# First layer's attention in a four-layer gated cross-attention block: PSUM banks moved from the value product to the scores

**Trace summary.** One profiled execution on the slowest core, in us unless ns is written; L12 is line 12 of the kernel. 1 busy time (PEld: TensorE's weight loads), 2 busy tenths in 40 slices (PEclk: granted clock), 3 DMA queues, 4 the chain that ended last, 5 costly groups with the idle time before them and its releaser, 6 DMA issues. The chain is left out here.

```text
span 2412.3 us, 42076 instructions
## 1 busy us (share of the span) xinstructions
PE 1944.4 (81%) x15713; PEld 1368.7 (57%) x15713; DVE 1597.2 (66%) x3016; ACT 1221.5 (51%) x2058; POOL 917.0 (38%) x892
## 2 busy tenths in 40 slices
PE   3689999999999961599999945069999995975758
PEld 3456656556556540388877832047777883553535
DVE  3677777777877542488877876268878885543445
ACT  0456566556656410377777731047777782221312
POOL 0276575666666600276767620042244200000000
PEclk7799999999999975699999976579999997996979
DMA  1200000000000005645555300654444410004500
GB/s 48 57 13 13 25 13 13 25 13 13 16 10 1 1 1 48 144 114 145 139 135 129 77 1 27 82 149 121 109 104 118 116 30 1 0 28 114 145 5 7
DMA packets 82787, 141.66 MB, mean 59 GB/s; under 512 B 25392, under 2 KB 63368, under 8 KB 77868
## 3 DMA queue, kind: packets, MB, share of 16 engines
q1 hardware_dynamic: 78278, 119.75, 21.7%
q10 hardware_dynamic: 4326, 19.45, 3.1%
HBM read 111.43 MB, written 27.75 MB: 58 GB/s over the span
## 5 line engine op out<-in xcount | busy, mean ns | idle before, releaser
L754 DVE CUSTOM_DVE_ANT_0 attn_prob<-attn_score,attn_bias 100x1444 f32<-100x1444 f32 x256 | 425.4, 1662 | 171.0 <-PE attn_score L593 164.7
L693 ACT ACTIVATE attn_prob<-attn_prob,attn_nmax 100x1444 f32<-100x1444 f32 x256 | 383.8, 1499 | 112.9 <-DVE attn_nmax L754 103.2
L977 POOL TENSOR_TENSOR attn_acc<-attn_acc,attn_z 121x400 f32<-121x400 f32 (+2 forms) x352 | 366.4, 1041 | 71.2 <-ACT attn_z L1136 24.0
L603 PEld LDWEIGHTS attn_ring<-k_ident,attn_prob 100*121 100x121 f32 (+1 forms) x3072 | 364.6, 186 | 24.2 <-issue 1.3
L1129 ACT ACTIVATE attn_z<-attn_score,attn_bias 121x400 f32<-121x400 f32 (+2 forms) x416 | 246.5, 593 | 255.6 <-PE attn_score L1014 252.5
L1014 PE MATMUL attn_score<-attn_Q,attn_kT 128*121 128x400 f32 (+2 forms) x832 | 356.5, 512 | 21.1 <-DVE attn_rm L1188 17.8
L603 PE MATMUL attn_ring<-k_ident,attn_prob 100*121 100x100 f32 (+1 forms) x3072 | 363.1, 268 | 0.0
L1025 PE MATMUL attn_av<-attn_z,attn_V 121*128 121x400 f32 (+2 forms) x832 | 356.6, 514 | 0.0
L1192 DVE SCALAR_TENSOR_TENSOR attn_rm<-attn_score,attn_bias,attn_rm 121x400 f32<-121x400 f32 (+2 forms) x384 | 242.5, 632 | 165.9 <-ACT attn_z L1129 161.6
L593 PE MATMUL attn_score<-attn_stack,attn_Q 72*100 72x512 bf16 (+1 forms) x768 | 212.6, 386 | 43.3 <-DMA attn_stack<-k 38.6
L538 POOL TENSOR_TENSOR attn_pT<-attn_pT,attn_GT 121x400 f32<-121x400 f32 x192 | 197.3, 1042 | 115.8 <-ACT attn_pT L686 115.2
(11 more groups left out here) (440 smaller groups left out, 2695.9 us busy)
## 6 DMA issues: line engine op xcount, KB each, us to landing
attn_stack<-k SPq DMA_DIRECT2D x192, 270.8 KB
k<-attn_kparts SPq DMA_DIRECT2D x16, 1083.0 KB, 4.4
attn_ctxT<-ctxT ACTq DMA_DIRECT2D x14, 722.0 KB, 5.0
attn_kT<-ctxT SPq DMA_DIRECT2D x10, 722.0 KB, 8.5
attn_V<-in_ctx SPq DMA_DIRECT2D x10, 665.5 KB
ctxT<-attn_ctxT SPq DMA_DIRECT2D x8, 722.0 KB, 3.2
attn_ctx<-in_ctx SPq DMA_DIRECT2D x8, 665.5 KB
attn_mask<-in_mask_BxSxS_ik ACTq DMA_DIRECT2D x7, 564.1 KB
```

What stands on the lines that cost most here:

```text
L603: i_ = nc.tensor.transpose(ps[0:kc, x * T:(x + 1) * T], prob[:, s % NP, c0:c0 + kc], ident[0:T, 0:T])
L693: nc.scalar.activation(p, p, ACT.Exp, bias=nmax[:, n % 2, h:h + 1], scale=-1.0, accum_out=den[:, n % 2, h:h + 1]).then_inc(prob_ready, 1)
L754: v.tensor_tensor_reduce(prob[:, s % NP, :], s_ps[0:T, 0:S2], bias[n % 2][:], 1.0, FLT_MAX, ALU.add, ALU.min, nmax[:, n % 2, h:h + 1]).the ...
L977: nc.gpsimd.tensor_tensor(a[0:kc, :], a[0:kc, :], zz[0:kc, c, :], ALU.add).then_inc(summed, 1)
```

**Old kernel.**

| | before |
|---|---|
| median of 3 runs | 2423.31 us (2414.46 to 2432.64) |
| the profiled execution, its time | 2414.07 us |
| the profiled execution, its span | 2412.3 us |
| granted TensorE clock, mean over the span | 0.896 |
| TensorE (PE) busy | 1944.4 us (81%) |
| VectorE (DVE) busy | 1597.2 us (66%) |
| ScalarE (ACT) busy | 1221.5 us (51%) |
| GpSimd (POOL) busy | 917.0 us (38%) |

**Reference program.**

```python
xn = layer_norm(ctx, g1, b1);  ln_lat = layer_norm(x, g2, b2)
q = ln_lat @ Wq
k, v = split(concatenate([xn, ln_lat], axis=1) @ Wkv, 2)
weight = einsum('bhld,bhnd->bhln', q * scale, k * scale)
weight = where(mask, weight, -FLT_MAX)          # the latents are never masked
weight = softmax(weight, axis=-1)
out = einsum('bhln,bhnd->bhld', weight, v)      # back to (b, l, heads * dim)
x = x + gate * (out @ Wout)
```

**Modification.** The number of score banks, `R0`, goes from 3 to 4, so the score product of a chunk waits for the maximum of the chunk four before it, and no longer of that three before it. The value sums of all steps share one bank in place of two by turns. So the first value product of a step waits for `divide` of the step just before it, and no longer of that two before it. No instruction is added or taken away, and each engine's order stays as it was.

```diff
-G0, NCH0, R0 = 4, NC_CTX + 1, 3
+G0, NCH0, R0 = 4, NC_CTX + 1, 4
@@
-        m_ps, av_ps = s_.banks("max", 1)[0], s_.banks("av", 2)
+        m_ps, av_ps = s_.banks("max", 1)[0], s_.banks("av", 1)[0]
@@ def values(k, c):
-                    if c == 0 and k >= 2:
-                        pe.wait_ge(y_ready, k - 1)
+                    if c == 0 and k:
+                        pe.wait_ge(y_ready, k)
                     if c == PARTS0[PART_OF0[c]][0]:
                         pe.wait_ge(p_ready, part(k, PART_OF0[c]) + 1)
-                    i_ = nc.tensor.matmul(av_ps[k % 2][:, 0:GT4], V[n % 2][0:kc, c, :], z[k % 3][0:kc, c, :],
+                    i_ = nc.tensor.matmul(av_ps[:, 0:GT4], V[n % 2][0:kc, c, :], z[k % 3][0:kc, c, :],
                                           start=(c == 0), stop=(c == NCH0 - 1))
@@ def divide(k):
-                    v.tensor_tensor(Y[k % 2][:], av_ps[k % 2][:, 0:GT4], R[k % 2][:], ALU.mult).then_inc(y_ready, 1)
+                    v.tensor_tensor(Y[k % 2][:], av_ps[:, 0:GT4], R[k % 2][:], ALU.mult).then_inc(y_ready, 1)
```

**Outcome.** The kernel now needs 1.8% more time.

| | before | after |
|---|---|---|
| median | 2422.77 us (4 runs, 2414.46 to 2432.64) | 2466.07 us (4 runs, 2458.0 to 2471.74) |
| ratio, 95% interval | | 1.0175 [1.0124, 1.0225] |
| profiled execution, span | 2412.3 us | 2460.4 us |
| granted TensorE clock, mean | 0.896 | 0.892 |
| PE / DVE / ACT / POOL busy | 1944.4 / 1597.2 / 1221.5 / 917.0 us | 1948.4 / 1597.2 / 1220.6 / 915.3 us |

The kernel became slower by 1.75%, some 43 us. The work of the engines is the same. The time went into TensorE's waits. These are the largest waits of the changed kernel's TensorE from 100 to 900 us, all ended by VectorE (us in total, times, the longest); line 1026 is the value product, 1225 the division. They answer to the two lower lines of the earlier trace rows.

What follows compares the result with a forecast made beforehand. TensorE was taken to set the pace in the first layer's attention. Ordinary steps 8, steps after statistics or variances 5, long waits 24, less 3 saved, made 34 us more: 2457 us, range 2434 to 2477.

Steps and rivals of the forecast that it cites:

- TensorE as the pace: First layer's attention: TensorE is busy 115.86 of 120 us, so its new waits lengthen the kernel nearly in full.
- The long wait, once per batch: First value product after the layer norm's step waits for the late division: about 3.4 us, 7 times, 24 us.
- The lower clock: After the longer pause once per batch, the clock may stay low a little longer; no size given.
- 24 ordinary steps: At an ordinary step's start, the first value product waits for the division: 0.3 to 0.4 us, 24 times, some 8 us.
- steps in which VectorE carries statistics or variances: After these steps VectorE should be somewhat behind at the division: another 5 us allowed.
- The saving that was not there: Fourth score bank removes some TensorE waits for score banks elsewhere: 2 to 3 us saved.
- The forecast's rival: VectorE less far behind hides the division, 17.8 us of bank waits go: near 2408 us; faster by over 1%, 0.04.
- What the forecast took as given: Once per batch VectorE works off the layer norm and reaches the division only at 434.37 us.

**Why the prediction was right: TensorE waits for a late division, once per step.**

**The main cause.** The change made the kernel slower by 43 us (2422.77 to 2466.07 us, ratio 1.0175 [1.0124, 1.0225]) because the only value bank must be emptied by VectorE's division before TensorE may begin the next step's value products. TensorE, which sets the pace of this stage, waited 71.4 us in 25 places for that division, and not at all before; 33.2 us of older waits for the running maximum and the score banks shrank to 5.1 us. With only the value bank changed and three score banks kept, the kernel took 2471.34 us, ratio 1.0195 [1.0165, 1.0225], and the stage itself, from its first division to its last, was as long as with four (739.1 and 740.1 us): the loss is the value bank's.

**TensorE as the pace.** The forecast said that a new TensorE wait lengthens the kernel nearly in full, as TensorE was busy 115.86 of 120 us. That held: its waits in the attention rose by 40.5 us (38.1 to 78.6), and the stage by 42.3 us. Each new wait also cost a restart, which the forecast didn't price: a wait of 1.44 us lengthened its step by 1.70, one of 0.75 us by 0.99, one of 0.65 us by 0.92, so about 0.26 us beside the wait. In the trace TensorE's weight load then starts only after the wait, at the same time as the product (both at 480.50 us in an ordinary step, behind a division that ended at 480.44), and no longer under the matmul before.

**The long wait, once per batch.** Forecast were 3.4 us in each of 7 batches, 24 us in all: a wait of over 7 us that swallows the old ones. Measured were waits of 7.5 to 7.8 us and 22.5 us in all. (The forecast put the start of the first value product at about 427.6 us, because it took the second half of a score product, at 428.27, for the start of it; the trace has 427.26. The sum doesn't rest on it.) The lower clock that the forecast thought possible after a longer pause, and did not price, came to little: over the seven steps behind these waits the granted clock was 0.897 of full speed in the mean before and 0.889 after. Single steps differ more: the one that grew least, by 1.8 us, had 0.84 before and 0.91 after, and the one that grew most, by 4.5 us, 0.92 and 0.87.

That VectorE's lateness sets the long wait was shown in two ways. With the division moved ahead of the last third of the layer norm's application the wait was 3.35 us and the kernel took 2436.05 us. With that application left out for six batches, in the kernel before and in the changed one, the wait was 0.65 us there and the step grew by 0.9 us; the change of banks then lengthened the stage by 29.3 us in place of 42.3, and the kernel by 20 us (2387.04 to 2407.36) in place of 43.

**The other steps were sized too small.** For the steps without a long wait the forecast allowed 8 us for 24 ordinary steps, at 0.3 to 0.4 us each, and 5 us more for steps in which VectorE carries statistics or variances. Measured were 2.6 us for the steps like the one sampled, but 11.1 us for those after statistics and 5.9 us for those after variances, 19.7 in place of 13. The reason lies in the sample. In that step four transposes stand between TensorE's last score product and its last value product, so the last maximum is done in time and the division starts at once. In a step without them, and without any layer norm, TensorE waited 0.65 us and lost 0.92: its last score must still pass through ScalarE and VectorE before the division. A step's price has to be read from each kind of step and not from one.

**The saving that was not there.** The forecast credited the fourth score bank with 2 to 3 us. With one value bank TensorE's waits in the attention were 77.2 us with three score banks and 78.6 us with four. The wait for the division stands ahead of the old score bank waits in TensorE's order, so those go with three banks too. The forecast's rival, that VectorE would run less far behind with one more bank to draw from and so hide the division, did not come about: the long waits were 7.5 to 7.8 us with either number of score banks.

These two errors have the same sign, 6.7 and some 3 us, and with the long waits' 1.5 us the other way they make up most of the 9 us between the forecast of 2457 and the 2466 measured.

**What the forecast took as given, and a reading that fell.** It said that VectorE reaches the division late because of the layer norm, and I first took the burst of 12 instructions at the step's end to be the reason. With these instructions spread over ten chunks in the changed kernel, the wait was still 4.28 us and the kernel took 2444.04 us: VectorE went without idle time from the second subtraction of the maximum to the division, 14 us later. In the unspread kernel it is busy for 23.4 us in that step, while a step without layer norm took only 20.3 us from division to division before the change. But not all of this is work: some 5.4 us (an estimate, worked out in the last section) are waits for GpSimd inside the application's instructions. How late VectorE would be without them was not measured.

The Trainium skill's page "Perfetto Trace Analysis", section "Optimization Strategy", says that the same gap repeating on the engine that should be saturated can mean that there isn't enough SBUF or PSUM for the next tile. This trace agrees: the gap at the value product recurs at the start of 25 steps, 71.4 us of waits with one bank, and is absent with two.

**What to carry to other kernels.**

Before a double buffer is given up, look at where its reader stands in its own engine's program, not at how long the reader takes: here the division takes 0.56 us, and TensorE waited up to 7.8 us for it, since a fixed order put other work ahead. Price every kind of step, and expect a wait on the engine that sets the pace to cost a little more than itself. And a wait seen in the profile is no measure of what more buffers of that kind bring, when another wait right ahead of it covers the same time. Nor is all busy time work: VectorE's instructions here kept most of their time with 2 columns in place of 128, because they were waiting.

**What the runs showed of the hardware.**

The duration of a VectorE instruction can hold a wait for GpSimd. The layer norm's application (121 partitions, from SBUF to SBUF) had a median of 340 ns in the first batch, where GpSimd's instructions leave gaps and only four of the twelve last longer than 350 ns, and 506 ns, with 2261 at the longest, in a step in which GpSimd's additions and products follow each other closely. Cut from 128 columns to 2 it still took 400 ns in the median and 2286 at the longest. So the time is waiting and not columns. The first batch, in the changed kernel (ns shortest/median/longest):

```profile
L1250 DVE TENSOR_SCALAR attn_V<-attn_ctx,attn_mv,attn_rs x12: 332/340/1427, 81.5 to 88.4; 121x128 f32<-121x128 f32 x12
```

The trace shows what the long ones wait for. This is the longest of the step that the changed kernel's long wait follows, between the GpSimd instructions (POOL) of the same time; start and duration in us:

```profile
451.51 1.08 POOL L977 TENSOR_TENSOR attn_acc<-attn_acc,attn_z 100x400 f32<-100x400 f32 x1
451.63 2.26 DVE L1250 TENSOR_SCALAR attn_V<-attn_ctx,attn_mv,attn_rs 121x128 f32<-121x128 f32 x1
452.55 1.26 POOL L963 TENSOR_TENSOR attn_V<-attn_V,L0a_g 121x512 f32<-121x512 f32 x1
```

It starts within the first of them and ends at 453.89, 0.08 us after the end of the second. All the long ones end in this way: of the 84 such instructions from 100 to 900 us, 49 took more than 0.35 us, and each of the 49 ended 0.080 to 0.087 us after the end of a GpSimd instruction; none of the 35 short ones lies wholly inside one. With two columns, each of the 24 long ones of 48 ended 0.022 to 0.027 us after such an end. When GpSimd is idle, the instructions follow each other every 0.26 us. So the twelve of that step would need 3.1 us, an estimate, and took 8.5: some 5.4 us of VectorE's busy time there are waits for GpSimd.

The Trainium skill's page "SBUF — State Buffer", section "SBUF: two separate sides", says that VectorE and GpSimd share a pair of ports under an exclusive lock, held for a whole instruction, when VectorE runs in a two-port mode. The times agree with that, as the long instructions end with GpSimd's; but no run took GpSimd's work away, so that this lock makes them is argued and not shown. Nor was it measured how much of the 7.55 us wait would go with it.
